# Context attention in turns of two chunks, its denominators inverted in a compact tile, and context of the masked attention held earlier

## What was changed

In the context attention, the units are ordered by turns of two chunks: scores of the first chunk, two maxima, scores of the second, two maxima, then all other units of both chunks, then the weighted values of two earlier chunks. The four rows of the sums that hold the denominators are gathered by four small transfers in a tile of 112x16, inverted there by one instruction, sent back to their rows by four more, and one product then spreads the inverses over the partitions; VectorE multiplies by them straight from PSUM. Before, the denominators were spread, copied by ScalarE, and inverted by four instructions of 128x112. "den" moves from chunk 5 to 9 and the third value unit from 9 to 10. TensorE's steps are written out without a loop; the other engines keep theirs. Outside of this stage, the tiles for the context of the masked attention are made earlier, and the transfers for its first four pairs are issued at the start of the second self-attention.

```diff
+def units_by_turn(plan, h):
+    turns = []
+    for m in range(CHUNKS // 2):
+        others = [(kind, k) for c in (2 * m, 2 * m + 1) for kind, k in plan.get(c, [])
+                  if h == 0 or kind not in ("den", "y")]
+        turns.append([("max", k) for k in range(4 * m, 4 * m + 4)] + others)
+    return turns
...
-    PLAN = {0: [("K", 0)], 2: [("K", 1)], 3: [("shift", 0)], 4: [("K", 2)], 5: [("den", 0)],
-            6: [("V", 0)], 7: [("shift", 1)], 8: [("V", 1)], 9: [("V", 2)], 11: [("y", 0)]}
+    PLAN = {0: [("K", 0)], 2: [("K", 1)], 3: [("shift", 0)], 4: [("K", 2)], 6: [("V", 0)],
+            7: [("shift", 1)], 8: [("V", 1)], 9: [("den", 0)], 10: [("V", 2)], 11: [("y", 0)]}
...
+        def den_row(g):
+            return sums[R * g + 24:R * g + 25, :, :, :].rearrange("p a b c -> p (a b c)").rearrange("p (r w) -> p r w", w=16)
...  SyncE
+                if h == 0 and units.has("den", s):
+                    sp.wait_ge(o_moved, s)
+                    for g in range(GROUPS):
+                        sp.dma_start(den[28 * g:28 * g + 28, :], den_row(g)).then_inc(den_gathered, 16)
+                    sp.wait_ge(rden_made, i)
+                    for g in range(GROUPS):
+                        sp.dma_start(den_row(g), den[28 * g:28 * g + 28, :]).then_inc(rden_spread, 16)
+                if units.has("K", s) and not first:
+                    stack_keys()
...  TensorE
             def step(s, u, i):
-                for c in range(CHUNKS):
-                    if has(s, 0, B):
-                        scores(s, u, i, c)
-                    for kind, k in Units.CHUNK_UNITS[u % 2][c]:
+                for m, turn in enumerate(Units.TURNS[u % 2]):
+                    for n, (kind, k) in enumerate(turn):
+                        if n in (0, 2) and has(s, 0, B):
+                            scores(s, u, i, 2 * m + n // 2)
                         if units.has(kind, s):
                             make[kind](s, u, i, k)
...
-            in_steps(pe, *steps, step)
+            for s in range(-3, B + 1):
+                step(s, s % SLOTS, s // 2)
...  VectorE
+                        elif kind == "den":
+                            units.wait_ready(dve, s, i, unit)
+                            wait_pos(dve, ready["y"], i - 1)
+                            nc.vector.tensor_tensor(heads[:].rearrange("p a b c -> p (a b c)"),
+                                                    sums[:].rearrange("p a b c -> p (a b c)"), bank[:, 0:BLK],
+                                                    ALU.mult).then_inc(read["den"], 1)
...
-                        nc.vector.reciprocal(rden[:, j, :, :], den[:, j, :, :]).then_inc(rden_made, 1)
...
+                    if h == 0 and units.has("den", s) and m == 2:
+                        dve.wait_ge(den_gathered, 16 * GROUPS * i)
+                        nc.vector.reciprocal(den[:], den[:]).then_inc(rden_made, 1)
...  SyncE, second self-attention
+            if held is not None:
+                for t in range(held.SLOTS):
+                    held.load_columns(sp, t, t)
+                    held.load_rows(sp, t, t)
...  SyncE, masked attention
-                wait_pos(sp, s_ready, t - 3)
-                for b in range(2):
-                    sp.dma_start(ctxT[:, u, b, :], dram["ctxT"][2 * t + b]).then_inc(ctx_loaded[u], 16)
+                if has(t, SLOTS, PAIRS):
+                    wait_pos(sp, s_ready, t - 3)
+                    held.load_columns(sp, t, u)
...
+                if has(t, SLOTS, PAIRS):
+                    wait_pos(sp, o_ready, t - 3)
+                    held.load_rows(sp, t, u)
```

More of the change, by code:

```diff
@@ L227, in _, with self_attention @@
                 sp.wait_ge(stored, 64)
-def self_attention(core, layer):
+def self_attention(core, layer, held=None):
     nc, dram, x, xT = core.nc, core.dram, core.x, core.xT
@@ L499, in _ @@
             in_steps(act, *steps, step)
-def units_by_chunk(plan, h):
-    chunks = []
-    for c in range(CHUNKS):
[L507 to L510, removed]
+def units_by_turn(plan, h):
[5 more added lines that the diff above has]
+    return turns
 class Units:
@@ L522 @@
     PER_STEP = {"V": 3, "K": 3, "max": 2 * CHUNKS, "shift": 2, "den": 1, "y": 1}
-    PLAN = {0: [("K", 0)], 2: [("K", 1)], 3: [("shift", 0)], 4: [("K", 2)], 5: [("den", 0)],
-            6: [("V", 0)], 7: [("shift", 1)], 8: [("V", 1)], 9: [("V", 2)], 11: [("y", 0)]}
-    CHUNK_UNITS = [units_by_chunk(PLAN, 0), units_by_chunk(PLAN, 1)]
-    ORDER = [[unit for chunk in chunks for unit in chunk] for chunks in CHUNK_UNITS]
+    PLAN = {0: [("K", 0)], 2: [("K", 1)], 3: [("shift", 0)], 4: [("K", 2)], 6: [("V", 0)],
+            7: [("shift", 1)], 8: [("V", 1)], 9: [("den", 0)], 10: [("V", 2)], 11: [("y", 0)]}
+    TURNS = [units_by_turn(PLAN, 0), units_by_turn(PLAN, 1)]
+    ORDER = [[unit for turn in turns for unit in turn] for turns in TURNS]
     PAIR = ORDER[0] + ORDER[1]
@@ L586, in context_attention @@
     P_SLOTS = 4
-    TAIL = 2
     core.measured = PAIRS - 1
@@ L608, in context_attention @@
         sums = sb("c0_sums", [128, HG, 2, S])
-        den = sb("c0_den", [128, HG, 2, S])
-        rden = sb("c0_rden", [128, HG, 2, S])
+        den = sb("c0_den", [PT, 16])
         heads = sb("c0_heads", [128, HG, 2, S])
@@ L620, in context_attention @@
         stacked = [sem(f"c0_stacked{v}") for v in range(2)]
-        rden_made = sem("c0_rden_made")
+        den_gathered, rden_made, rden_spread = (sem(f"c0_{n}") for n in ("den_gathered", "rden_made", "rden_spread"))
         k_hi_made, k_split, top_made, ident_made = (sem(f"c0_{n}") for n in (
             "k_hi_made", "k_split", "top_made", "ident_made"))
-        e_ready, p_ready, av_done, o_moved, heads_made = (sem(f"c0_{n}") for n in (
-            "e_ready", "p_ready", "av_done", "o_moved", "heads_made"))
+        e_ready, p_ready, av_done, o_moved = (sem(f"c0_{n}") for n in ("e_ready", "p_ready", "av_done", "o_moved"))
         ready = {k: sem(f"c0_{k}_ready") for k in Units.PER_STEP}
@@ L678, in step @@
                     sp.dma_start(Qst[v][0:128:64, :, :, :], zeros[0:2]).then_inc(stacked[1 - h], 16)
-                    if not first:
-                        stack_keys()
+                if h == 0 and units.has("den", s):
[7 more added lines that the diff above has]
+                    stack_keys()
             in_steps(sp, *steps, step)
@@ L767, in denominators @@
                 units.wait_free(pe, s, h, i, ("den", 0))
-                pe.wait_ge(o_moved, s)
+                pe.wait_ge(rden_spread, 16 * GROUPS * i)
                 nc.tensor.matmul(ring[units.bank(h, ("den", 0))][:, 0:BLK], sum_row[:], sums[:],
@@ L774, in output @@
                 units.wait_free(pe, s, h, i, ("y", 0))
-                pe.wait_ge(heads_made, i)
+                units.wait_read(pe, s, i, ("den", 0))
                 bank = ring[units.bank(h, ("y", 0))]
@@ L811, in step @@
             def step(s, u, i):
-                for c in range(CHUNKS):
-                    if has(s, 0, B):
-                        scores(s, u, i, c)
-                    for kind, k in Units.CHUNK_UNITS[u % 2][c]:
+                for m, turn in enumerate(Units.TURNS[u % 2]):
+                    for n, (kind, k) in enumerate(turn):
+                        if n in (0, 2) and has(s, 0, B):
+                            scores(s, u, i, 2 * m + n // 2)
                         if units.has(kind, s):
                             make[kind](s, u, i, k)
[L818 to L825, removed]
+                    for at in (2 * m - 2, 2 * m - 1):
+                        if at >= 0 and has(s, 0, B):
+                            weighted_values(s, u, i, at)
+                        if at < 0 and has(s, 1, B + 1):
+                            weighted_values(s - 1, (u - 1) % SLOTS, i, at + CHUNKS)
+                if s == -3:
                     queries()
-            in_steps(pe, *steps, step)
+            for s in range(-3, B + 1):
+                step(s, s % SLOTS, s // 2)
         @block.vector
@@ L849, in move_sums @@
                     if h == 1:
-                        wait_pos(dve, heads_made, i)
+                        wait_pos(dve, read["den"], i)
                     nc.vector.tensor_copy(sums[:, :, 1 - h, :], psO[:, :, 0:S]).then_inc(o_moved, 1)
-                for c in range(CHUNKS):
-                    if c == 2 * TAIL - 1 and isinstance(s, int) and s >= B - 2:
+                for m, turn in enumerate(Units.TURNS[h]):
+                    if m == 1 and isinstance(s, int) and s >= B - 2:
                         move_sums()
-                    for kind, k in Units.CHUNK_UNITS[h][c]:
+                    for kind, k in turn:
                         if not units.has(kind, s):
                             continue
-                        if (kind, k) == ("max", 2 * TAIL + 1) and has(s, 1, B - 2):
+                        if (kind, k) == ("max", 5) and has(s, 1, B - 2):
                             move_sums()
@@ L934, in move_shift @@
```

(44 more changed lines are left out.)

## What the kernel has to compute

```python
# layer 0: 16 heads over the context
qh, kh, vh = (einsum('bsd,hdk->bhsk', a, W) for a, W in ((x, W_q), (ctx, W_k), (ctx, W_v)))
attn = softmax(einsum('bhqk,bhsk->bhqs', qh, kh) / sqrt(8))
x = layernorm(x + einsum('bhqs,bhsk->bhqk', attn, vh) @ W_o.T + b_o)
...
# layer 1: one head of 128 over the same context, with the mask of valid rows
```

## The kernel as it stood

| what | value |
|---|---|
| time, median of 3 runs | 1786.72 us (1785.4 to 1792.52) |
| the profiled execution | 1802.85 us, span 1800.7 us |
| TensorE busy (matmul) | 1538.4 us, 85% |
| VectorE busy | 984.7 us, 55% |
| ScalarE busy | 866.4 us, 48% |
| mean granted clock of TensorE | 0.906 |
| scores of the context attention, first and last start | 236.6 and 980.3 us |
| 768 maxima on VectorE | 480.8 us |

### One profiled run, no edit

One profiled execution on the slowest core, in us unless ns is written; L12 is line 12 of the kernel. 1 busy time (PEld: TensorE's weight loads), 2 busy tenths in 40 slices (PEclk: granted clock), 3 DMA queues, 4 the chain that ended last, 5 costly groups with the idle time before them and its releaser, 6 DMA issues. The chain is left out here.

```text
span 1800.7 us, 45718 instructions
## 1 busy us (share of the span) xinstructions
PE 1538.4 (85%) x17226; PEld 1037.8 (58%) x17226; DVE 984.7 (55%) x2226; ACT 866.4 (48%) x1409; POOL 361.9 (20%) x314
## 2 busy tenths in 40 slices
PE   5995699999989999999988599889966677769997
PEld 2662166666656566665666477646633444648886
DVE  3554467776767676776773566555443333371223
ACT  1444056665666565665666422333334444463441
POOL 4442222222222222222210200054200000010000
PEclk9996589999999999999999599899978888789999
DMA  3003133333323233332320100000079998200000
GB/s 98 1 0 128 44 95 95 96 96 94 95 72 88 82 95 95 86 82 79 90 57 2 71 1 1 6 1 0 0 212 232 245 251 212 119 1 1 1 0 21
DMA packets 65969, 137.08 MB, mean 76 GB/s; under 512 B 30080, under 2 KB 39664, under 8 KB 64912
## 3 DMA queue, kind: packets, MB, share of 16 engines
q1 hardware_dynamic: 65808, 134.68, 27.7%
HBM read 89.45 MB, written 0.92 MB: 50 GB/s over the span
## 5 line engine op out<-in xcount | busy, mean ns | idle before, releaser
L868 DVE TENSOR_REDUCE c_thirds<-c_ring 112x1 f32<-112x500 f32 x768 | 480.8, 669 | 222.0 <-PE c_ring L746 221.8
L950 ACT ACTIVATE c_P<-c_psE 125x896 f32<-125x896 f32 x384 | 348.7, 921 | 176.5 <-PE c_psE L789 175.8
L746 PE MATMUL c_ring<-c_Kst,c_Qst 64*112 64x500 f16 x768 | 200.5, 417 | 43.2 <-DVE c_thirds L868 14.4
L703 POOL TENSOR_TENSOR c_k_hi<-c_keys_f,c_one 128x500 f16<-128x500 f32 x96 | 97.9, 1020 | 547.0 <-ACT c_keys_f L925 249.0
L789 PEld LDWEIGHTS c_psE<-c_Qst,c_Kst 64*125 64x125 f16 x3072 | 124.5, 137 | 115.1 <-ACT c_P L950 54.7
L789 PE MATMUL c_psE<-c_Qst,c_Kst 64*125 64x112 f16 x3072 | 170.7, 232 | 19.1 <-issue 18.1
L801 PE MATMUL c_psO<-c_P,c_V 125*32 125x168 f32 x3072 | 172.7, 318 | 0.0
L746 PEld LDWEIGHTS c_ring<-c_Kst,c_Qst 64*112 64x112 f16 x768 | 72.8, 133 | 98.2 <-DVE c_thirds L868 51.4
L737 PE MATMUL c_ring<-c_ctxT,c_wk 128*128 128x500 f32 x192 | 121.8, 722 | 6.8 <-DMA c_ctxT<-in_ctxT 6.0
L313 POOL TENSOR_TENSOR s_Kbd<-s_K,head_of_row 128x896 f32<-128x896 f32 x64 | 106.6, 1688 | 104.0 <-PE s_psS L367 95.2
L1605 ACT ACTIVATE m_hidden<-m_psH,m_b 128x448 f32<-128x448 f32 x128 | 74.9, 633 | 101.2 <-PE m_psH L1535 101.0
(11 more groups left out here) (273 smaller groups left out, 2363.9 us busy)
## 6 DMA issues: line engine op xcount, KB each, us to landing
c_ctxT<-in_ctxT SPq DMA_DIRECT2D x64, 750.0 KB, 5.0
c_Kst<-c_k_hi SPq DMA_DIRECT2D x256, 93.8 KB
c_rows<-in_ctx SPq DMA_DIRECT2D x32, 672.0 KB
c_Kst<-c_k_lo SPq DMA_DIRECT2D x128, 93.8 KB
c_Qst<-c_q_hi SPq DMA_DIRECT2D x256, 14.0 KB
c_mask<-in_mask SPq DMA_DIRECT2D x32, 82.0 KB
c_rows<-in_ctx SPq DMA_DIRECT2D x32, 78.0 KB
c_Qst<-c_q_lo SPq DMA_DIRECT2D x128, 14.0 KB
```

What stands on the lines that cost most here:

```text
L703: nc.gpsimd.tensor_tensor(k_hi[:, 1 - h, part], keys_f32[:, part], one[:].to_broadcast([128, THIRD]), ALU.mult).then_inc(k_hi_made, 1)
L746: nc.tensor.matmul(ring[units.bank(h, unit)][0:PT, 0:THIRD], Qst[v][strips[half], g, 2 * half:2 * half + 2, :], Kst[v][strips[half], g, TH ...
L868: nc.vector.tensor_reduce(thirds[:, tile, third:third + 1], bank[0:PT, 0:THIRD], AX.X, ALU.max).then_inc(read["max"], 1)
L950: nc.scalar.activation(P[:, c % P_SLOTS, :, :].rearrange("p g (a n) -> p a g n", a=2), psE[0:CHUNK, c % 2, :, 0:2 * GC].rearrange("p a (g ...
```

## Measured

Slower: a run takes 2.5% more time than it did.

| | before | after |
|---|---|---|
| median time | 1787.65 us (4 runs, 1785.4 to 1792.52) | 1832.85 us (4 runs, 1830.38 to 1837.17) |
| ratio | | 1.0252, 95% interval 1.0223 to 1.0281 |
| span of the profiled execution | 1800.7 us | 1830.6 us |
| TensorE, VectorE, ScalarE busy | 1538.4, 984.7, 866.4 us | 1519.4, 932.1, 856.5 us |
| mean granted clock of TensorE | 0.906 | 0.922 |

The change makes the kernel 45 us slower. Every engine is less busy than before and the clock is higher, so what was added is waiting.

The account below looks back on a forecast made before the run. TensorE was taken to set the pace in the context attention, with DMA holding the masked attention. 1787 + 90 - 30 - 35 = 1812 us; likeliest 1808 us, range 1758 to 1848.

Parts of the forecast that it names:

- the forecast one: Context attention: key or value product behind four maxima waits for VectorE's second read; 0.64 us more a turn, 90 us.
- the new order, some 3 us in each of 30 steps: Context attention: a turn with a key product goes from 3.26 to 3.9 us; 90 us in 30 steps.
- as the ring may cost less: Context attention: waiting on the three banks may cost less than counted, so likeliest time 1808 us instead of the sum 1812.
- TensorE's loop written out, 5 to 6 us six times: Context attention: each loop turn left 3.48 us empty and a lower clock behind it; removing it gives 30 us back.
- four pairs of the masked attention loaded early: Four of 16 pairs, 12.3 MB, come during self-attention: 50 us less traffic, some 15 given back, 35 us counted.
- hardly shows: Context attention: what replaces VectorE's four reciprocals was said to hardly show; no term in the sum.
- eight more transfers fit on the queue of longer steps: Context attention: the queue was said to have room for eight more transfers in longer steps; no term in the sum.
- the four reciprocals were idle-time work: Context attention: VectorE's four reciprocals were said to run in its idle time; no gain counted for removing them.
- the two gains: TensorE's loop removed in the context attention, 30 us; four masked-attention pairs loaded early, 35 us.
- The way in which the time was to end at 1747 us: Context attention: TensorE's wait behind the maxima mostly hidden, 25 us instead of 90; faster by over 0.5% had chance 0.32.

## Looking back

### Why the prediction was half right

It forecast 1808 us, 20 us slower, in a range of 1758 to 1848; 1832.85 us were measured, 45 us slower. The main cause was the forecast one. The new order of the units, four maxima in a row and everything else behind them, costs 83 us: with that order against the old one, everything else but the place of one value product the same (the denominators inverted as before in both), the kernel took 1818.95 against 1735.46 us. The mechanism is that of the ring, whose three banks must be read before they are written again: TensorE waits 0.34 us ahead of the fourth maximum and 0.17 to 0.47 us ahead of the key or value product, in each of six turns of a step. With VectorE reducing half the columns, a turn fell from 3.98 to 3.47 us.

| step of the prediction | forecast | measured |
|---|---|---|
| the new order, some 3 us in each of 30 steps | +90, less 4 in the likeliest time "as the ring may cost less" | +83 (1818.95 against 1735.46); 3.1 us a step (25.65 against 22.52, means of 25 steps) |
| TensorE's loop written out, 5 to 6 us six times | -30 | -26 (1858.84 with the loop, 1832.85 without) |
| four pairs of the masked attention loaded early | -35 | -28, by the length of that stage in the two profiles (18 to 37 in five other kernels); not run alone |
| denominators gathered, inverted and spread: "hardly shows" | 0 | +14 (1832.85 against 1818.95 with the old way) |

The forecast's own terms are all within 7 us of what was measured, the early loads in part by luck, as the spread of that stage is wider. The right column adds up to 83 - 26 - 28 + 14 = 43, near the 45 us measured (by each run's ratio to the kernel before instead of by medians, the order is 85 us, the loop 25, the denominators 17). The rows of the order and of the denominators are steps of one chain of runs, so the sum tests only the other two: together they give 54 us in the table, and with these two alone in place the kernel was 52 us faster than before (1735.46 against 1787.65). What failed is the sentence that the denominators' new way hardly shows and that eight more transfers fit on the queue of longer steps. The first half of it, that the four reciprocals were idle-time work, was right: with them back in the changed kernel, the steps that have them were as long as those that don't, 25.6 us. But the transfers, put at nothing, cost 14 us (1832.85 with them, 1818.95 without), a price that their 1.8 KB each do not show. Four of them take 3.1 us to issue and VectorE waited 27.1 us in all for their landing, 14 times; 4.3 of these and the way back stand unhidden at the end of the stage, 6 us there. How the other 8 come about over the steps was not followed one by one. In the old order, with shorter steps, the same way costs 42 us (1777.27 against 1735.46). There TensorE waited longer at a time, and its granted clock was 0.97 over the stage, against 1.00. So the two parts of the change are not independent: next to the slow order the transfers cost a third of what they cost next to the old one.

The rest of what was missed lies in the two gains, which came out 4 and 7 us smaller. The way in which the time was to end at 1747 us, that most of TensorE's wait behind the maxima is hidden and costs 25 us, did not happen; it is 83 us.

One more assumption, made after the result, was that taking away the wait on VectorE would return its whole price. With VectorE reducing half the columns the kernel came 28 us down (one run of 1804.9 us), not 100: the queue of SyncE fills an even step to 25.6 us, keys come late as soon as steps get shorter, and behind these longer waits TensorE's granted clock was 0.96 over the stage, against 0.99.

The Trainium skill says, in "DMA: Bandwidth & Descriptors", "Rules for kernel authors", that a transfer should be issued early and waited for late, so that its fixed cost overlaps with compute. This case agrees: in the stage's steps the wait on the first journey was at most 2.4 us from 500 to 800 us, at the end of the stage it was 4.29 us. The same rules say that spreading transfers over several issuing engines saves issue time only; that would be at most the 8.2 us that the denominators take of the queue in an even step here. It was not tried.

### What to carry to other kernels

With a ring of a few banks and an engine that empties them at a known rate, look at what stands behind a run of units for the slower engine: filler work belongs between them, not behind them, and a turn that happens to have the new order in the trace before gives its price in advance. A tiny instruction that replaces work in an engine's idle time gained nothing here, and when its operand has to travel by DMA, the travel, the issuing and the in-order wait are its real size. After taking away one wait, look for the next one right behind it: here an issuing queue that was 25.6 us full in a step of 25 to 26, and a clock that fell behind the longer waits.

### What the runs showed of the hardware that was not expected

- Short waits left the clock of TensorE alone; where waits of over 1 us came often, it fell. In the changed kernel TensorE was busy 257.90 of 300 us (500 to 800 us), with waits of 0.2 to 0.5 us in every turn, and the granted clock was 0.99, near the 2.4 GHz level. Before, busy 277.92 of the same 300 us, with empty stretches of 3.5 us and more at the turns of the loop, it was 0.95. After such a gap eight scores took 0.68 us, later 0.44. With VectorE reducing half the columns TensorE was busy 274.81 of the 300 us, more than in the changed kernel, but it stood still for 1 us or more nine times, against twice, and the granted clock was 0.96; after a wait of 1.49 us eight scores took 0.67 us.
- A transfer of 1.8 KB between partitions, one row to 28 partitions or back, holds the issuing queue for 0.75 us (median of 64), longer than one of 94 KB of keys, some 0.6 us.
- 12 MB of transfers at the start of the second self-attention, 210 GB/s in the stretch where they ran, did not lengthen that stage (147.3 us after, 148.0 before).
